# Reordering a four-stage pipeline of two transformer layers on five engines: one table load, two query steps and a drain step change places

## The chip, the cores and the metric

The kernel runs on one core of a Trainium2 chip. A core has TensorE (PE, matrix products and transposes, with its weight loads as PEld), VectorE (DVE), ScalarE (ACT), GpSimd (POOL) and SyncE (SP, which here only issues DMAs). Each engine works through its own list of instructions in order; semaphores tie the lists together. The metric is the time of one execution in microseconds (us), smaller is better.

## The reference, cut to what matters

Sixteen sequences of 128 tokens with 128 channels pass two layers. The first is a mixture of three experts whose input is the normalised tokens, an attention over a context of 120 rows, and a condition vector; the second is a block with windowed self-attention, top-16 cross-attention to the same context, and a gated MLP, each behind a modulated layer norm.

```python
nx = layer_norm(x); ev = softmax(nx Wq (ctx Wk)^T / sqrt(128)) (ctx Wv)
c = concat(nx, ev, cond)
routed = sum_e softmax(c router)_e * (silu(c e_w1[e]) e_w2[e])
x = x + sigmoid(silu(c gate_w1) gate_w2) * (routed out_w)          # x1
h = ln(x) * (1 + sc1) + sh1                                        # h1T
x = x + g1 * (window_attention(h) w_so)                            # xA
h = ln(x) * (1 + sc2) + sh2                                        # h2T
s = (h w_q) (ctx w_k)^T / sqrt(8)         # 16 heads, 120 keys     # S
x = x + g2 * ((softmax over the 16 largest s) (ctx w_v) w_co)      # x3
h = ln(x) * (1 + sc3) + sh3                                        # h3T
x = x + g3 * ((silu(h w_a) * (h w_b)) w_m2)                        # x4
```

## The kernel before, in words

The work is cut into 8 pairs of sequences (2 x 128 tokens). A pair needs four turns of one loop: `iterations` (L256 to L260) writes out 11 turns, and in turn i the pairs i, i-1, i-2 and i-3 are at stages 0 to 3. The list `live` names the stages present: turns 0 to 2 fill the pipeline, turns 3 to 7 have all four stages, turn 8 has stages 1 to 3, turn 9 has 2 and 3, turn 10 has 3 alone. Every engine has its own `body(i, live)` that writes out by hand in which order it takes the steps of these stages; that order is the schedule, and no planner stands behind it. All is fp32.

The steps around the change, by what is handed on:

- Mixture (stage 1). PE computes the experts' outputs with `experts_out` (L1320), ACT copies a part out with `z_copy` (L933), DVE mixes them in `experts` (L684, L687) and adds gate and residual in `residual` (L697), then `stats` (L645). The gate's tanh is `gate_tanh` (L1048, L1051) on ACT. POOL's `normalise` (L438 to L449) turns the statistics into z1, PE transposes z1 (`turned`, L1276), ACT modulates it into h1T (`modulated`, L886), PE's `window_qk` makes window queries and keys, ACT writes k1T (L965), and SP spreads k1T into the block-diagonal kbd1 with 16 DMAs (L341 to L349), for which the next `window_scores` on PE wait.
- Window attention (stage 2, begun at the end of stage 1). DVE's `window_shift` (L737) takes a maximum and subtracts it, four times for a pair; ACT takes the exponentials (L1056), PE transposes. Its residual gives xA, its norm z2.
- Queries (stage 2). PE transposes z2, ACT modulates it into h2T (L889) with `modulated(2, ...)`, PE multiplies with wq, ACT copies with `queries_copy` (L1058) into qcT, PE makes eight blocks of scores with `cross_scores` (L1389; each on 32 of the array's 128 rows), ACT copies each into S with `scores_copy` (L948, L953).
- Top 16 (stages 2 and 3). For each of the eight blocks DVE's `top16` (L656) takes two rounds of MAX8 and MATCH_REPLACE8, POOL's `shift` (L467) subtracts the row maximum, ACT's `exps` (L909) takes the exponential, POOL's `keep_top` (L486) keeps the 16; for the sums POOL's `shift_top` (L476), ACT's `exps_top` (L913), DVE's `softmax_sum` (L673), POOL's `widen` (L494).
- Cross-attention's end (stage 3). PE's `probs_T` (L1283) transposes the eight blocks, ACT's `pcT_copy` (L898) copies them, PE's `cross_values` (L1300) multiplies with the values and then transposes the widened shares, ACT's `oc_copy` (L917) copies, POOL's `divide` (L503) multiplies, PE multiplies with wco, ACT's `gated(2, ...)` makes y2T, PE turns it back, DVE's `x_after_cross` (L767) makes x3, POOL normalises to z3, ACT modulates to h3T.
- Gated MLP (stage 3). PE's `swiglu_in`, ACT's `silu_a` and `linear_b`, POOL's `swiglu` (L462), PE's product with wm2, ACT's `gated(3, ...)`, PE's `turned`, DVE's `x_after_swiglu` (L773, L776), the store by SP.

An `ACT_TABLE_LOAD` stands where ACT goes from one family of functions to another: in a full turn before the first silu of the mixture, before the first exponential behind the tanh, before the first silu of the MLP and before the first exponential behind it. `keep_busy(n, count)` (L1224) issues `count` products of the identity that nobody reads. In the PE list the last steps of a turn wait for `x4_ok` in `probs_T(i3, 0)` (L1288).

Of the kernel before, what the change touches and what calls it, by code (L numbers as in the profile page):

```python
# [6 lines left out]
def pixart_layers_kernel(nc: bass.Bass, I, out: bass.AP):  # L7
# [46 lines left out]
    with ctx:  # L54
# [355 lines left out]
        def _(pool):  # L410
# [101 lines left out]
            def body(i, live):  # L512
# [26 lines left out]
                if 3 in live:  # L539
                    shift(i3, 1, 3)  # L540
                    shift_top(i3, 1)
                    keep_top(i3, 1, 2)
                    keep_top(i3, 1, 3)
                    widen(i3, 1)
                    divide(i3, 0)
                if 1 in live:
                    pool.wait_ge(pe_z1, after(i1 - 1, 1))
                    normalise(mv1_ok, ln1_ok, z1_ok, x1, mv1, ln1, z1, EPS1, i1)
                if 2 in live:
                    shift(i2, 0, 0)  # L550
# [38 lines left out]
        def _(dve):  # L589
# [188 lines left out]
            def body(i, live):  # L778
                i1, i2, i3 = i - 1, i - 2, i - 3
                if 2 in live:  # L780
                    window_shift(i2, 2)
                    window_shift(i2, 3)
                if 3 in live:
                    top16(i3, 1, 1)
                if 1 in live:
                    if live == range(2):
                        fold()
                    router_max(i1)
# [18 lines left out]
                if 3 in live:  # L807
                    softmax_sum(i3, 1)
                if 1 in live:
                    experts(i1, 1)  # L810
                    residual(i1)
                    stats(x1_ok, st1_ok, mv1_ok, x1, st1, mv1, i1)
                if 2 in live:
                    top16(i2, 0, 0)
# [24 lines left out]
                if 3 in live:  # L839
                    x_after_swiglu(i3)  # L840
# [5 lines left out]
        def _(act):  # L846
# [216 lines left out]
            def body(i, live):  # L1063
# [49 lines left out]
                if 1 in live:  # L1113
                    gate_tanh(i1)
                if 1 in live:
                    z_copy(i1, 0)
# [4 lines left out]
                if 3 in live:  # L1121
                    exps_top(i3, 1)
                    exps(i3, 1, 2)
                if 2 in live:
                    act.wait_ge(modw_ok, after(i2, 1))
                    act.wait_ge(pe_z2, after(i2, 1))
                    modulated(2, h2T_ok, h2T, 5, of_window)
                    queries_copy(i2)
                if 3 in live:
                    exps(i3, 1, 3)  # L1130
                    oc_copy(i3, 0)
                if 3 in live:
                    pcT_copy(i3, 4)
                    pcT_copy(i3, 5)
                if 2 in live:
                    scores_copy(i2, 0)
                if 3 in live:
                    pcT_copy(i3, 6)
                    pcT_copy(i3, 7)
                if 1 in live:  # L1140
# [4 lines left out]
                if 2 in live:  # L1145
                    scores_copy(i2, 1)
# [65 lines left out]
        def _(pe):  # L1212
# [87 lines left out]
            def cross_values(j, b):  # L1300
# [4 lines left out]
                for n in range(4):  # L1305
                    for gq in range(NG):
                        r = mm(ps[32 * gq:32 * gq + 32, 512 * OC_BANK[b]:512 * OC_BANK[b] + L],
                               vbdc[:, b * NG + gq, n, :], pcT[:, 4 * gq + n, :], n == 0, n == 3)
                pe.wait_ge(rcw_ok, after(j, 2, b + 1))
# [202 lines left out]
            def body(i, live):  # L1512
# [59 lines left out]
                if 3 in live:  # L1572
                    cross_values(i3, 0)
                if 2 in live:
# [10 lines left out]
                if 3 in live:  # L1585
                    probs_T(i3, 6)
                    probs_T(i3, 7)
                if 1 in live:
                    pe.wait_ge(t2_ok, after(i1, 2, 1))
                    if live == range(2):  # L1590
                        keep_busy(2, 14)
                    turned(2, z1, z1_ok, i1).then_inc(pe_z1, 1)
                if 3 in live:
                    cross_values(i3, 1)
                if 1 in live:
                    if live == range(2):
                        pe.wait_ge(mods_ok, N_MODS)
                    window_qk(i1)
                if 3 in live:
# [3 lines left out]
                if 2 in live:  # L1603
                    cross_scores(i2, 3)
                    cross_scores(i2, 4)
                    cross_scores(i2, 5)
# [78 lines left out]
```

## Time and profile before

| | us |
|---|---|
| median of three runs | 512.56 (511.09, 513.58, 512.56) |
| the profiled execution's own time | 512.59 |
| its span, first to last instruction | 510.8 |
| PE busy | 426.6 (84%) |
| DVE busy | 369.5 (72%) |
| ACT busy | 338.7 (66%) |
| POOL busy | 268.9 (53%) |
| mean granted TensorE clock | 0.872 of full |

The span is what the trace covers; 1.8 us of the execution's own time lie around it. "Busy" counts an engine's instructions, not its waits, and a matmul's end is modelled. A granted clock of 1.00 is 2.4 GHz, 0.50 is 1.2 GHz; a value between is a mean over a stretch with both. In a list of waits "A <- B" means that A's engine sat idle and the event that released it came from B. In a timeline a row is a run of like instructions with its start, its length, and in brackets the idle time of the engine before it.

### The profile page before, as it was taken

How to read it: one execution, taken by the hardware profiler on the slowest of the kernel's cores; microseconds unless marked ns; L12 is line 12 of the kernel's file. 1: busy time of each engine (PE TensorE's matmuls, PEld its weight loads, DVE VectorE, ACT ScalarE, POOL GpSimd, SP SyncE). 2: the span in 40 equal slices, each digit the busy share in tenths (PEclk: the TensorE clock that was granted, in tenths of full speed). 3: DMA queues.
4: the chain of work that ended last, by engine and by line, in shares of the span. 5: the costliest groups of instructions: out<-in, count | busy, mean ns of one | idle time of the engine just before them, and what ended most of it. 6: DMA issues, size and time to landing. Idle time of an engine off the chain costs nothing.

```text
span 510.8 us, 12106 instructions
## 1 busy us (share of the span) xinstructions
PE 426.6 (84%) x3729; PEld 313.0 (61%) x3729; DVE 369.5 (72%) x1976; ACT 338.7 (66%) x801; POOL 268.9 (53%) x436
## 2 busy tenths in 40 slices
PE   6996897898888888989989798988898975876475
PEld 6785573577466746775669466955685554534353
DVE  1222549879897989896979699969796989485800
ACT  2254655577898679966797689767985783456324
POOL 5203115454766376646664577456737674556532
PEclk9699896689999999997899799978997898559559
DMA  8200001010101010101010101010010001000000
GB/s 245 92 0 23 20 1 34 23 28 2 33 22 40 3 31 23 39 2 32 23 28 15 31 11 26 28 31 10 22 44 1 9 23 55 0 2 10 10 2 11
DMA packets 21034, 13.86 MB, mean 27 GB/s; under 512 B 6100, under 2 KB 20490, under 8 KB 20970
## 3 DMA queue, kind: packets, MB, share of 16 engines
q1 hardware_dynamic: 18370, 9.67, 7.1%
q0 software_dynamic: 592, 2.03, 1.2%
q10 hardware_dynamic: 2008, 1.38, 1.0%
q8 instruction: 30, 0.49, 0.4%
q14 instruction: 34, 0.28, 0.2%
HBM read 6.06 MB, written 1.05 MB: 14 GB/s over the span
## 4 chain that ended last, share of the span: by engine, by line
PE 46%; DVE 15%; ACT 15%; issue 13%; POOL 8%; DMA 1%; SPq 1%; POOLq 0%; ACTq 0%; DVEq 0%
PE ps L1216 36%; PE ps L1219 10%; DVE S L664 3%; DVE Sb L671 3%; DVE top L661 2%; ACT u L945 2%; DVE top L667 2%; ACT E_ L911 2%; POOL E_ L472 2%; DVE st L650 1%; POOL ln L445 1%; ACT L1017 1%; POOL z L448 1%; ACT sa L939 1%; DMA rowt<-in_L_xcond_e_b 1%
## 5 line engine op out<-in xcount | busy, mean ns | idle before, releaser
L491 POOL TENSOR_TENSOR E_<-E_,Sb 128x480 f32<-128x480 f32 x64 | 76.8, 1206 | 51.2 <-ACT E_ L911 48.6
L472 POOL TENSOR_TENSOR E_<-S,top 128x480 f32<-128x480 f32 x64 | 63.9, 999 | 31.0 <-DVE top L661 30.6
L661 DVE MAX8 top<-S 128x8 f32<-128x120 f32 x256 | 52.7, 268 | 26.9 <-ACT S L953 26.9
L671 DVE MATCH_REPLACE8 Sb<-top,S 128x120 f32<-128x120 f32 x256 | 65.6, 268 | 0.0
L664 DVE MATCH_REPLACE8 S<-top,S 128x120 f32<-128x120 f32 x256 | 65.6, 268 | 0.0
L1219 PE MATMUL ps<-ident,E_ 128*120 128x128 f32 (+1 forms) x262 | 50.2, 341 | 11.6 <-ACT ocu L920 9.3
L1219 PEld LDWEIGHTS ps<-ident,E_ 128*120 128x120 f32 (+1 forms) x262 | 39.5, 172 | 26.4 <-ACT ocu L920 11.9
L667 DVE MAX8 top<-S 128x8 f32<-128x120 f32 x256 | 53.1, 270 | 0.0
L906 ACT COPY pcT<-ps 120x512 f32<-120x512 f32 x64 | 37.4, 589 | 10.7 <-PE ps L1219 10.6
L953 ACT ACTIVATE S<-ps 128x480 f32<-128x480 f32 x64 | 35.8, 577 | 12.4 <-PE ps L1216 11.7
L1216 PE MATMUL ps<-kbdc,qcT 32*128 32x480 f32 x128 | 42.0, 796 | 1.1 <-ACT qcT L1060 0.7
L911 ACT ACTIVATE E_<-E_ 128x480 f32<-128x480 f32 x64 | 37.5, 600 | 6.8 <-POOL E_ L472 6.8
L442 POOL TENSOR_SCALAR ln<-mv 128x2 f32<-128x2 f32 x32 | 7.2, 224 | 62.6 <-DVE mv L653 61.6
L465 POOL TENSOR_TENSOR u<-u,sa 128x256 f32<-128x256 f32 x32 | 23.0, 727 | 24.8 <-ACT u L945 23.3
L925 ACT ACTIVATE hT<-ps,modm 128x128 f32<-128x128 f32 x96 | 27.4, 367 | 11.2 <-PE ps L1216 11.2
L1216 PE MATMUL ps<-h3T,wm 128*128 128x256 f32 x128 | 32.3, 397 | 2.7 <-ACT h3T L889 2.1
L1219 PE MATMUL ps<-ident,z 128*128 128x128 f32 x64 | 17.6, 328 | 15.3 <-POOL z L448 14.7
L1216 PE MATMUL ps<-nxT,ew 128*128 128x256 f32 x96 | 29.7, 389 | 0.0
L1216 PEld LDWEIGHTS ps<-h3T,wm 128*128 128x128 f32 x128 | 24.4, 200 | 7.8 <-issue 2.7
L1216 PE MATMUL ps<-evT,ew 128*128 128x256 f32 x96 | 28.5, 379 | 0.0
L1216 PE MATMUL ps<-ew2o,hT 128*128 128x128 f32 x192 | 24.1, 275 | 0.2 <-ACT prT L1046 0.2
L1216 PE MATMUL ps<-pcT,vbdc 120*32 120x128 f32 x512 | 21.0, 315 | 3.4 <-ACT pcT L906 3.4
(215 smaller groups left out, 1042.9 us busy)
## 6 DMA issues: line engine op xcount, KB each, us to landing
kbdc<-kcT SPq DMA_DIRECT2D x128, 7.5 KB
kbd<-k1T SPq DMA_DIRECT2D x112, 8.0 KB
ew<-in_L_xcond_e_w ACTq DMA_DIRECT2D x1, 1152.0 KB
xM<-xA SPq DMA_DIRECT2D x8, 128.0 KB, 2.1
xB<-xM SPq DMA_DIRECT2D x8, 128.0 KB
c<-in_ctx SPq DMA_DIRECT2D x8, 120.0 KB, 2.2
vcM<-vcA SPq DMA_DIRECT2D x8, 120.0 KB, 2.6
vcB<-vcM SPq DMA_DIRECT2D x8, 120.0 KB, 2.5
```

The source lines that it names most:

```text
L472: g.tensor_tensor(E_[:, b, h:h + 4, :], S[:, b, h:h + 4, :], top[:, b, h:h + 4, 0:1].to_broadcast([L, 4, LC]), ALU.subtract) \
L491: g.tensor_tensor(E_[:, b, h:h + 4, :], E_[:, b, h:h + 4, :], Sb[:, b, h:h + 4, :], ALU.mult) \
L661: v.max(top[:, b, h, 0:8], S[:, b, h, :]).then_inc(max1_ok, 1)
L664: v.match_replace(S1[:, h % 4, :], top[:, b, h, 0:8], S[:, b, h, :], GONE).then_inc(rep1_ok, 1)
L667: v.max(top[:, b, h, 8:16], S1[:, h % 4, :]).then_inc(max2_ok, 1)
L671: v.match_replace(Sb[:, b, h, :], top[:, b, h, 8:16], S1[:, h % 4, :], GONE).then_inc(rep2_ok, 1)
L906: a.copy(pcT[:, 4 * c:4 * c + 4, :], bank(PCT_BANK[t], LC).rearrange("p (h t) -> p h t", h=4)) \
L911: a.activation(E_[:, b, 4 * c:4 * c + 4, :], E_[:, b, 4 * c:4 * c + 4, :], ACT.Exp).then_inc(E_ok, 1)
L925: a.activation(hT[:, 2 * e + c, b, :], bank(E_BANK[e], C, TP * c + L * b, TP * c + L * b + L), ACT.Silu, bias=of_mix(f"EB{2 * e + c}", b)) ...
L953: a.mul(S[:, b, 4 * c:4 * c + 4, :], bank(SC_BANK[t], L, 0, 4 * LC) .rearrange("p (h k) -> p h k", k=LC), SC1).then_inc(S_ok, 1)
L1216: return t_.matmul(o, l, r, start=start, stop=stop)
L1219: return t_.transpose(o, x, ident[0:x.shape[0], 0:x.shape[0]])
```

## The change

It changes only orders, and adds one small filler:

- ACT: `exps(i3, 1, 2)` moves up to right behind `gate_tanh`, in front of the two `z_copy`, so that the table load happens there. `modulated(2)` now follows `z_copy(i1, 1)` directly; `oc_copy(i3, 0)` and `exps(i3, 1, 3)` stand between it and `queries_copy`; `exps_top(i3, 1)` comes behind `queries_copy`. `scores_copy(i2, 0)` moves ahead of `pcT_copy(i3, 5)`, `scores_copy(i2, 1)` ahead of `modulated(1)`.
- POOL: `keep_top(i3, 1, 2)` ahead of `shift_top(i3, 1)`; `widen(i3, 1)` behind the normalisation to z1.
- DVE: `softmax_sum(i3, 1)` behind the mixture, the residual and its statistics, which now run in a row. `window_shift` 2 moves from the start of a turn to the end of the turn before, ahead of `x_after_swiglu`. In turn 9 `x_after_swiglu` moves into turn 10, behind `top16(i3, 1, 1)`.
- PE: the transposition of the shares leaves `cross_values` and becomes `shares_of_cross`; `cross_values(i3, 1)` goes ahead of the transposition of z1 and its shares behind it. `cross_scores` 3 goes between `probs_T` 6 and 7, `cross_scores` 4 and 5 go ahead of the product with wco. In turns 2 to 8 five `keep_busy` products stand ahead of `cross_values(i3, 1)`.

```diff
@@ -538,14 +538,15 @@
                     normalise(mv2_ok, ln2_ok, z2_ok, xA, mv2, ln2, z2, EPS1, i2)
                 if 3 in live:
                     shift(i3, 1, 3)
+                    keep_top(i3, 1, 2)
                     shift_top(i3, 1)
-                    keep_top(i3, 1, 2)
                     keep_top(i3, 1, 3)
-                    widen(i3, 1)
                     divide(i3, 0)
                 if 1 in live:
                     pool.wait_ge(pe_z1, after(i1 - 1, 1))
                     normalise(mv1_ok, ln1_ok, z1_ok, x1, mv1, ln1, z1, EPS1, i1)
+                if 3 in live:
+                    widen(i3, 1)
                 if 2 in live:
                     shift(i2, 0, 0)
                 if 3 in live:
@@ -778,10 +779,11 @@
             def body(i, live):
                 i1, i2, i3 = i - 1, i - 2, i - 3
                 if 2 in live:
-                    window_shift(i2, 2)
                     window_shift(i2, 3)
                 if 3 in live:
                     top16(i3, 1, 1)
+                    if live == range(3, DEPTH):
+                        x_after_swiglu(i3 - 1)
                 if 1 in live:
                     if live == range(2):
                         fold()
@@ -804,12 +806,11 @@
                     top16(i3, 1, 3)
                 if 1 in live:
                     experts(i1, 0)
-                if 3 in live:
-                    softmax_sum(i3, 1)
-                if 1 in live:
                     experts(i1, 1)
                     residual(i1)
                     stats(x1_ok, st1_ok, mv1_ok, x1, st1, mv1, i1)
+                if 3 in live:
+                    softmax_sum(i3, 1)
                 if 2 in live:
                     top16(i2, 0, 0)
                 if 0 in live:
@@ -836,7 +837,8 @@
                         conditions()
                 if 1 in live:
                     window_shift(i1, 1)
-                if 3 in live:
+                    window_shift(i1, 2)
+                if 3 in live and live != range(2, DEPTH):
                     x_after_swiglu(i3)
 
             iterations(body)
@@ -1112,38 +1114,39 @@
                     pcT_copy(i3, 2)
                 if 1 in live:
                     gate_tanh(i1)
+                if 3 in live:
+                    exps(i3, 1, 2)
                 if 1 in live:
                     z_copy(i1, 0)
                 if 3 in live:
                     pcT_copy(i3, 3)
                 if 1 in live:
                     z_copy(i1, 1)
-                if 3 in live:
-                    exps_top(i3, 1)
-                    exps(i3, 1, 2)
                 if 2 in live:
                     act.wait_ge(modw_ok, after(i2, 1))
                     act.wait_ge(pe_z2, after(i2, 1))
                     modulated(2, h2T_ok, h2T, 5, of_window)
+                if 3 in live:
+                    oc_copy(i3, 0)
+                    exps(i3, 1, 3)
+                if 2 in live:
                     queries_copy(i2)
                 if 3 in live:
-                    exps(i3, 1, 3)
-                    oc_copy(i3, 0)
-                if 3 in live:
+                    exps_top(i3, 1)
                     pcT_copy(i3, 4)
+                if 2 in live:
+                    scores_copy(i2, 0)
+                if 3 in live:
                     pcT_copy(i3, 5)
-                if 2 in live:
-                    scores_copy(i2, 0)
-                if 3 in live:
                     pcT_copy(i3, 6)
                     pcT_copy(i3, 7)
+                if 2 in live:
+                    scores_copy(i2, 1)
                 if 1 in live:
                     act.wait_ge(pe_z1, after(i1, 1))
                     act.wait_ge(pe_v1, after(i1 - 1, 1))
                     act.wait_ge(modi_ok, after(i1, 1))
                     modulated(1, h1T_ok, h1T, 2, of_in)
-                if 2 in live:
-                    scores_copy(i2, 1)
                 if 3 in live:
                     oc_copy(i3, 1)
                 if 2 in live:
@@ -1306,6 +1309,8 @@
                     for gq in range(NG):
                         r = mm(ps[32 * gq:32 * gq + 32, 512 * OC_BANK[b]:512 * OC_BANK[b] + L],
                                vbdc[:, b * NG + gq, n, :], pcT[:, 4 * gq + n, :], n == 0, n == 3)
+
+            def shares_of_cross(j, b):
                 pe.wait_ge(rcw_ok, after(j, 2, b + 1))
                 back_to(bank(OC_BANK[b], C, L, 2 * L), rcw[:, :, :].rearrange("p h d -> p (h d)")).then_inc(pe_o2, 1)
 
@@ -1571,6 +1576,7 @@
                     gate_T(i1)
                 if 3 in live:
                     cross_values(i3, 0)
+                    shares_of_cross(i3, 0)
                 if 2 in live:
                     pe.wait_ge(y1T_ok, after(i2, 2))
                     pe.wait_ge(h2T_ok, after(i2, 2))
@@ -1584,26 +1590,30 @@
                     cross_scores(i2, 2)
                 if 3 in live:
                     probs_T(i3, 6)
+                if 2 in live:
+                    cross_scores(i2, 3)
+                if 3 in live:
                     probs_T(i3, 7)
                 if 1 in live:
                     pe.wait_ge(t2_ok, after(i1, 2, 1))
-                    if live == range(2):
-                        keep_busy(2, 14)
+                    keep_busy(2, 14 if live == range(2) else 5)
+                if 3 in live:
+                    cross_values(i3, 1)
+                if 1 in live:
                     turned(2, z1, z1_ok, i1).then_inc(pe_z1, 1)
                 if 3 in live:
-                    cross_values(i3, 1)
+                    shares_of_cross(i3, 1)
                 if 1 in live:
                     if live == range(2):
                         pe.wait_ge(mods_ok, N_MODS)
                     window_qk(i1)
+                if 2 in live:
+                    cross_scores(i2, 4)
+                    cross_scores(i2, 5)
                 if 3 in live:
                     pe.wait_ge(ocT_ok, after(i3, 2))
                     pe.wait_ge(pcT_ok, after(i3, 8))
                     mm(bank(6, C, 0, TP), wco[:, :], flat(ocT)).then_inc(pe_y2, 1)
-                if 2 in live:
-                    cross_scores(i2, 3)
-                    cross_scores(i2, 4)
-                    cross_scores(i2, 5)
                 if 3 in live:
                     turned(7, y2T, y2T_ok, i3).then_inc(pe_y2t, 1)
                 if 0 in live:
```

## Rows read from the trace of the kernel before

**Rows 1.** Windows by turn, turns 4 to 6: length, busy of PE, PEld, DVE, ACT, POOL, PEclk, DMA.
```profile
154.96:206.98 52.02, 44.57 (x450) 33.15 (x452) 45.35 (x243) 41.52 (x100) 32.49 (x53) 1.00 0.09 24
206.98:260.79 53.81, 48.34 (x450) 35.94 (x452) 45.41 (x243) 41.53 (x100) 32.65 (x53) 0.90 0.09 23
260.79:312.76 51.97, 46.49 (x450) 34.51 (x452) 45.23 (x243) 41.52 (x100) 32.42 (x53) 0.93 0.09 23
```

**Rows 2.** All waits of the execution: who waited for whom, total, times, longest.
```profile
DVE top L661 <- ACT S L953: 26.9, 8, 6.7
```

**Rows 3.** Timeline of ACT in turn 6.
```profile
276.69 0.46 ACT L1051 ACTIVATE th<-ps,gb2h 128x256 f32<-128x256 f32 x1
...
280.06 0.27 ACT L935 COPY zb<-ps 128x128 f32<-128x128 f32 x1 [0.81 <-PE ps L1216]
280.34 1.28 ACT L915 ACT_TABLE_LOAD   x1
281.64 0.42 ACT L915 ACTIVATE tops<-tops 128x256 f32<-128x256 f32 x1
...
282.45 0.79 ACT L889 ACTIVATE h2T<-ps,modw 128x128 f32<-128x128 f32 x2
284.10 0.47 ACT L1060 ACTIVATE qcT<-ps,cols 128x256 f32<-128x256 f32 x1 [0.85 <-PE ps L1216]
```

**Rows 4.** Timeline of PE in turn 6.
```profile
279.86 0.38 PE L1219 MATMUL ps<-ident,z 128*128 128x128 f32 x2
...
281.40 0.33 PE L1219 MATMUL ps<-ident,rcw 128*128 128x128 f32 x1
283.39 0.67 PE L1216 MATMUL ps<-h2T,wq 128*128 128x256 f32 x2 [1.66 <-ACT h2T L889]
...
286.42 1.98 PE L1216 MATMUL ps<-kbdc,qcT 32*128 32x480 f32 x6
...
290.08 0.64 PE L1219 MATMUL ps<-ident,z 128*128 128x128 f32 x2
...
299.92 0.67 PE L1219 MATMUL ps<-ident,z 128*128 128x128 f32 x2 [1.06 <-POOL z L448]
```

**Rows 5.** Timeline of DVE in turn 6.
```profile
280.51 0.34 DVE L687 SCALAR_TENSOR_TENSOR t<-ps,pr,zb 128x128 f32<-128x128 f32 x1
...
289.02 0.84 DVE L661 MAX8 top<-S 128x8 f32<-128x120 f32 x4 [3.56 <-ACT S L953]
```

**Rows 6.** Timeline of PE in turn 4, the turn at full clock.
```profile
175.43 0.38 PE L1219 MATMUL ps<-ident,z 128*128 128x128 f32 x2
...
178.96 0.67 PE L1216 MATMUL ps<-h2T,wq 128*128 128x256 f32 x2 [1.66 <-ACT h2T L889]
...
181.53 1.08 PE L1216 MATMUL ps<-kbdc,qcT 32*128 32x480 f32 x6
182.54 1.09 PE L1219 MATMUL ps<-ident,E_ 128*120 128x128 f32 x8
184.84 0.67 PE L1219 MATMUL ps<-ident,z 128*128 128x128 f32 x2 [1.21 <-POOL z L448]
185.44 1.08 PE L1216 MATMUL ps<-pcT,vbdc 120*32 120x128 f32 x32
...
194.14 0.67 PE L1219 MATMUL ps<-ident,z 128*128 128x128 f32 x2 [0.95 <-POOL z L448]
```

**Rows 7.** A window inside turn 6 with the low clock; columns as in rows 1.
```profile
286.00:288.00 2.00, 2.00 (x9) 0.59 (x7) 0.00 (x0) 0.59 (x1) 1.83 (x6) 0.50 0.49 134
```

**Rows 8.** Timeline of SP's queue in turn 6.
```profile
293.85 11.74 SPq L344 DMA_DIRECT2D kbd<-k1T  x16
```

**Rows 9.** Timeline of PE and DVE in the drain, turns 9 and 10.
```profile
453.35 2.91 PE L1216 MATMUL ps<-kbdc,qcT 32*128 32x480 f32 x4
...
493.53 3.41 PE L1216 MATMUL ps<-ident 128*128 128x128 f32 x18
...
470.34 0.42 DVE L776 TENSOR_TENSOR x<-ps,x 128x256 f32<-128x256 f32 x1 [5.23 <-PE ps L1219]
```

More of the change, by code:

```diff
@@ L1127, in body @@
                     modulated(2, h2T_ok, h2T, 5, of_window)
+                if 3 in live:
+                    oc_copy(i3, 0)
+                    exps(i3, 1, 3)
+                if 2 in live:
                     queries_copy(i2)
                 if 3 in live:
-                    exps(i3, 1, 3)
-                    oc_copy(i3, 0)
-                if 3 in live:
+                    exps_top(i3, 1)
                     pcT_copy(i3, 4)
-                    pcT_copy(i3, 5)
                 if 2 in live:
@@ L1137, in body @@
                 if 3 in live:
+                    pcT_copy(i3, 5)
                     pcT_copy(i3, 6)
                     pcT_copy(i3, 7)
+                if 2 in live:
+                    scores_copy(i2, 1)
                 if 1 in live:
```

## The prediction, before the changed kernel had run

> **What bounds the kernel now.** I read the windows by turn first, then the list of waits, then the timelines of single engines in one turn. A full turn takes 52 to 54 us, and no engine is busy in all of it: DVE leads with 45.4, PE follows with 44.6 to 48.3 [rows 1]. The three turns do the same work and differ by TensorE's clock: 1.00 in turn 4, 0.90 and 0.93 in turns 5 and 6. So two things cost: waits between engines, and a clock at its lower level.
>
> The largest wait of DVE is for the first block of cross scores, 26.9 us in 8 turns [rows 2]. In turn 6 DVE sits 3.56 until 289.02, so it had ended the mixture's statistics at 285.46 [rows 5]. The way to those scores, backwards: the three score products start at 286.42, the product with wq at 283.39 after PE had idled 1.66 [rows 4], because h2T came at 282.45 [rows 3]. Yet the z2 that h2T is made of was turned at 279.86 [rows 4]. Between lie a table load of 1.28 and two exponentials of another stage [rows 3]. The reader is to see a step that was ready at about 280.5 and ran two microseconds later, behind work that was not its own.
>
> PE's idling has a second price. In turn 6 the clock stands at 0.50, its lower level of 1.2 GHz, in the stretch behind that gap [rows 7], and the same three products take 1.98 instead of the 1.08 of turn 4 [rows 4, 6]. From z2 to z3 (the transpositions at 279.86 and 299.92) turn 6 needs 20.06, turn 4 18.71: this stretch costs 1.35 [rows 4, 6]. It stands in four turns, 5 to 8. Turn 5 is 1.84 longer than turn 6 because of a second low stretch behind z3 [rows 1]; that one stands in three turns, 5, 7 and 8.
>
> **The change part by part.** All clock times are those of turn 6.
>
> *Table load and h2T.* The tanh ends at 277.15 [rows 3]. Load and one exponential (0.6, taken as long as its two neighbours need) end at 279.0. The second copy of the mixture got its data at 280.06 [rows 3], so the load now lies in a wait and costs nothing; without that cover it would cost 1.28. h2T follows that copy and z2's transposition, at about 280.5, two microseconds earlier. The Trainium skill, "ScalarE: Activation LUTs", section "What ACT_TABLE_LOAD costs", adds about 1.38 us of draining to a load of 1.283; here the next activation starts 1.30 behind the load's start [rows 3], so the trace agrees with the load and shows no draining behind it. The sum goes by the row.
>
> *wq and qcT.* PE finishes the shares at 281.73 [rows 4], which now ends last, so wq starts at 281.7 instead of 283.39. From wq to the scores turn 6 takes 3.03 [rows 4]. At least 0.67 for the product and 0.47 for qcT remain [rows 3, 4]; with an exponential and the copy of the cross output in front of qcT and two transposition steps beside it I take 1.4, near the low end because the wait for that copy goes away. Scores start at 283.1, 3.3 earlier. DVE got its block 2.60 behind their start at the low clock [rows 4, 5]; with 1.08 for 1.98 it is 1.7, so 284.8.
>
> *DVE in a row.* Mixture, residual, statistics and the sum run from 280.51; the same instructions ended at 285.46 with a wait among them [rows 5], so DVE is free at 285.0 to 285.46. I take 285.2: scores and DVE arrive together, and the 3.56 of idling goes. What is late next is the path over z1.
>
> *z1.* PE now has in front of it: three score blocks 1.08, two `probs_T` 1.09, `cross_values` 1.08 [rows 6]; a fourth score block alone, 0.73 (two took 2.91 at the low clock [rows 9], so 1.45 for one, and half of that at the full clock); five fillers, 0.95 (5/9 of 3.41 [rows 9], halved for the full clock); 0.2 of waits for copies: 5.1 in all, so z1 is turned at 288.2. POOL has z1 ready by then, since `widen` now stands behind it; `widen` and the early `keep_top` cost nothing, as POOL waits there for ACT.
>
> *z1 to z3.* Turn 4 takes 9.30 [rows 6]. `cross_values`, 1.08, no longer follows z1, but h1T must be waited for anyway; two score blocks ahead of wco add about 0.9, which eats the slack that DVE had at x3. I take 9.2, bounds 8.5 and 10.2. So z3 comes at 297.4, 17.54 behind z2: 1.17 less than turn 4, 2.52 less than turn 6. The 16 DMAs behind k1T, 11.74 of issue [rows 8], begin earlier by about as much and stay just hidden. Behind z3 ACT and PE run as before.
>
> *Turn's end.* `window_shift` 2 fills DVE's wait for y3T, and turn's start is PE's, gapless until the shares; cost and gain nothing. Turns 0 to 2: a filler more and an earlier score copy, between +1.0 and -0.5, taken as 0.
>
> *Drain.* In turn 9 DVE idles 5.23 before the MLP's residual [rows 9]; the top 16 of turn 10 move in front, so at most 5.2 come off. Against it stands the lone fourth block in turn 9, 1.45 at low clock [rows 9], which makes z3 and all behind it later; PE's first `probs_T` of turn 10 and SP's store, with the load of xB queued behind it, wait for that residual. Bounds -5.2 and +1.5; I take -2.0, nearer the middle because POOL's list, not DVE, then leads to the last `cross_values`.
>
> *The sum.* Six turns (3 to 8) by 1.17: -7.0. The first low stretch goes in four turns by 1.35: -5.4, since PE's gaps of 1.66 ahead of it go. New gaps arise later in the turn, before y2T and before z3, so I charge one second stretch more, +1.8. Drain -2.0. Together -12.6 from the profiled execution's own 512.59 (span 510.8 and 1.8 around it; the median of the runs is 512.56, the same): **500.0 us**. The clock is the weakest term: turn 4 had the same gap as turn 6 and stayed at 1.00 [rows 1, 6], so the same work meets a low stretch in one turn and not in another, and rivals A and B have their chances from that. The Trainium skill, "TensorE: Matmul & The Clock Gate", section "What's actually happening", says that the observation of PE's activity runs freely and isn't aligned with the kernel; turns 4 and 6 agree with it.
>
> **Rivals.**
>
> *A, more: no low stretch at all.* -7.0, -5.4, also -5.4 for the second one in three turns (1.8 each), -2.0: 492.8. For it speaks a denser PE between 281 and 289; against it the new gaps.
>
> *B, slower: the low clock meets the longer work in front of z1.* If the clock is at 1.2 GHz from the scores on, the 5.1 become 9.8 (1.98, 2.18, 2.16, 1.45, 1.9 and 0.2), and z1 comes at 292.9, 2.8 later than 290.08 [rows 4]; against a turn like 4 that is 4.2. A mean of 3.3 lost in such a turn stands against 1.8 won in another; with the drain's 2.0 it decides from three turns of six. In four turns, as many as had the first stretch before: 4 x 3.3 - 2 x 1.8 - 2 = +7.6, 520. Against it: PE no longer starves just ahead of that stretch.
>
> *C, no change: z1 is the new wait.* If the lone block, the copies and the fillers hold z1 back 1.2 longer, the k1T DMAs and y2T come no earlier than in turn 4, and the turns keep their length; the first stretch's 5.4 is then given back by two or three more of the second kind and little is left but the drain: 511.
>
> *D, the draining.* By the page named above the exponential would end at 280.4, the second copy at 281.3, wq 0.9 later; as a mechanism of this kernel that is 6 x 0.9: 505.4. The load's row speaks against it.
>
> **How the numbers follow.** Forecast 0.59 (its own range 495 to 506, from the bounds of z1 to z3 and of the drain), A 0.15, B 0.10, C 0.13, D 0.03. A measurement of this kernel tells about 0.5%, 2.6 us, from no change. Forecast, A, D and the lower edge of C make faster 0.79; the rest of C and B's mildest end make same 0.12; slower 0.09. The range 490 to 512 leaves out most of B, the upper edge of C and the lower edge of A, under 0.2.
>
> **What would show it.** In the changed profile: a table load behind the tanh with the copies unmoved; h2T's start at most 0.8 behind the start of z2's transposition; PE's 1.66 gone; DVE's wait for S below 0.5 in turns 3 to 8; z2 to z3 at 17.5; the clock at 1.00 where the first stretch was. A z1 more than 9 behind z2, or a clock of 0.50 in front of it, proves B or C. In the drain: no DVE idling before top 16 of turn 10.

## The result, and the profile after

The changed kernel takes 500.35 us (median of 4 runs, 493.19 to 503.63), the kernel before 512.95 (4 runs): ratio 0.9673, 95% interval 0.9573 to 0.9773. The medians are of all runs, while a ratio here is taken from the fast runs alone (two of these four), so it isn't the quotient of the medians. The forecast was 500.0. Run again later beside other kernels it took 502.48 (6 runs, 497.38 to 508.02) against 511.08 for the kernel before, ratio 0.9832 (0.9761 to 0.9902), an interval that doesn't exclude a gain of less than 2%. By the medians its gain is 9 to 13 us; ten runs of one program spread over 15 us, and a few us between two kernels mean nothing by themselves. What follows rests on stretches of the trace that repeat to about 0.01 us where the clock is 1.00.

The profiled execution takes 498.60 us, span 496.8, mean granted clock 0.917 (before 512.59, 510.8, 0.872). The same three turns as [rows 1], by the windows view: length, busy of PE, PEld, DVE, ACT, POOL, PEclk, DMA share, GB/s.

```profile
204.84:257.68 52.84, 48.09 (x461) 35.71 (x462) 45.82 (x244) 41.33 (x100) 32.62 (x53) 0.97 0.09 24
257.68:307.54 49.86, 45.97 (x460) 34.34 (x462) 45.72 (x244) 41.20 (x100) 32.60 (x53) 1.00 0.09 25
307.54:359.03 51.49, 47.78 (x460) 35.77 (x462) 45.73 (x244) 41.31 (x100) 32.64 (x53) 0.97 0.09 24
```

At the same clock of 1.00, turn 5 here and turn 4 before, PE works more (45.97 against 44.57, from the fillers and the lone block) and DVE as much, yet the turn takes 49.86 instead of 52.02. Of these 2.16, 1.4 are a pause of PE that lies in the window of turn 4 before, dealt with below; the rest is the change. The next rows say where. ACT in turn 6, from the timeline:

```profile
273.58 0.46 ACT L1053 ACTIVATE th<-ps,gb2h 128x256 f32<-128x256 f32 x1
274.06 1.28 ACT L913 ACT_TABLE_LOAD   x1
275.36 0.60 ACT L913 ACTIVATE E_<-E_ 128x480 f32<-128x480 f32 x1
...
276.95 0.27 ACT L937 COPY zb<-ps 128x128 f32<-128x128 f32 x1 [0.34 <-PE ps L1219]
277.23 0.81 ACT L891 ACTIVATE h2T<-ps,modw 128x128 f32<-128x128 f32 x2
```

The load sits right behind the tanh and the next exponential starts 1.30 behind the load's start. The second copy of the mixture still waits 0.34 for PE: the load was hidden whole. PE in the same turn:

```profile
276.75 0.38 PE L1222 MATMUL ps<-ident,z 128*128 128x128 f32 x2
...
278.45 0.60 PE L1219 MATMUL ps<-h2T,wq 128*128 128x256 f32 x2
...
280.04 1.08 PE L1219 MATMUL ps<-kbdc,qcT 32*128 32x480 f32 x6
281.05 0.65 PE L1222 MATMUL ps<-ident,E_ 128*120 128x128 f32 x4
281.74 1.07 PE L1219 MATMUL ps<-kbdc,qcT 32*128 32x480 f32 x2
282.74 0.65 PE L1222 MATMUL ps<-ident,E_ 128*120 128x128 f32 x4
283.23 1.28 PE L1219 MATMUL ps<-ident 128*128 128x128 f32 x10
284.44 1.08 PE L1219 MATMUL ps<-pcT,vbdc 120*32 120x128 f32 x32
285.45 0.44 PE L1222 MATMUL ps<-ident,z 128*128 128x128 f32 x2
...
287.90 1.07 PE L1219 MATMUL ps<-kbdc,qcT 32*128 32x480 f32 x4
288.91 0.70 PE L1219 MATMUL ps<-ocT,wco 128*128 128x256 f32 x2
290.22 0.68 PE L1222 MATMUL ps<-ident,y2T 128*128 128x128 f32 x2 [0.61 <-ACT y2T L897]
...
294.70 0.67 PE L1222 MATMUL ps<-ident,z 128*128 128x128 f32 x2 [0.61 <-POOL z L448]
```

Against [rows 4, 6]: the wait of 1.66 ahead of the product with wq is gone, and PE has no gap from z2 (276.75) to z1 (285.45). Score blocks that stand directly behind one another are called a group here; each uses 32 rows of its own. One block alone, two and three together take 1.07, 1.07 and 1.08: a block more in the same group costs nothing, a group more costs 1.0. z2 to z1 is 8.70 and z2 to z3 17.95, to within 0.01 in every turn from 3 to 7. DVE and POOL beside it:

```profile
280.03 1.06 DVE L707 TENSOR_TENSOR x<-dl,x 128x256 f32<-128x256 f32 x1
...
282.40 0.78 DVE L662 MAX8 top<-S 128x8 f32<-128x120 f32 x4
...
290.99 0.43 DVE L772 TENSOR_TENSOR x<-ps,xB 128x256 f32<-128x256 f32 x1 [0.91 <-issue]
```
```profile
279.61 1.20 POOL L491 TENSOR_TENSOR E_<-E_,Sb 128x480 f32<-128x480 f32 x1 [0.56 <-ACT E_ L913]
280.77 0.64 POOL L506 TENSOR_TENSOR ocT<-ocu 128x128 f32<-128x128 f32 x1
```

DVE no longer waits for scores in turns 3 to 8: the list of waits of the whole execution has 2.4 us instead of 26.9 [rows 2], in turns 2 and 9.

```profile
DVE top L662 <- ACT S L955: 2.4, 2, 1.3
```

It now waits 0.91 ahead of x3, where it had no wait in turns 3 to 8 before; its row of turn 6 there:

```profile
296.68 0.41 DVE L771 TENSOR_TENSOR x<-ps,xB 128x256 f32<-128x256 f32 x1
```

The add that forms x1 takes 1.06 where it took 0.42 before; more of that below.

Where the 14.0 us between the two profiled spans lie, by the starts of PE's transpositions:

| stretch | before | after | difference |
|---|---|---|---|
| start to z2 of turn 3 | 123.42 | 124.18 | +0.8 |
| z2 to z3, turns 3 to 8 | 117.67 | 108.70 | -9.0 |
| z3 to the next z2, six times | 193.44 | 194.41 | +1.0 |
| z2 to z3, turn 9 | 22.50 | 18.18 | -4.3 |
| z3 of turn 9 to the end | 53.77 | 51.33 | -2.4 |

Not all that a stretch behind z3 has beyond 31.9 us is the clock. PE also pauses once, in the middle of a run of like products in turn 4, waiting for nothing that the profile shows:

```profile
216.12 0.49 PE L1219 MATMUL ps<-p1T,ones 128*32 128x64 f32 x18 [1.07 <-issue]
```

The kernel before has this pause in the same products of turn 3, at 164.51 with 1.20, so the two about cancel in the table. Nine of the fourteen profiled executions have one, of 0.96 to 1.58, in turn 3 or 4. Its cause stays open.

### The profile page after: what moved, and what is told of

Read it like the earlier page. It is cut to its first block, busy times and chain, and to the rows that moved or that the text cites. A ratio compares the mean times of both kernels' runs of the same rounds, so it can differ in the third digit from the quotient of the medians.

```text
span 496.8 us, 12239 instructions
## 1 busy us (share of the span) xinstructions
PE 425.4 (86%) x3799; PEld 315.7 (64%) x3799; DVE 371.8 (75%) x1976; ACT 336.9 (68%) x801; POOL 269.4 (54%) x436
## 4 chain that ended last, share of the span: by engine, by line
PE 61%; ACT 12%; issue 11%; POOL 7%; DVE 4%; DMA 1%; SPq 1%; ACTq 0%; POOLq 0%; DVEq 0%
PE ps L1219 47%; PE ps L1222 15%; ACT u L947 2%; ACT E_ L913 2%; POOL E_ L491 2%; POOL ln L445 1%; ACT L1019 1%; POOL E_ L472 1%; POOL z L448 1%; ACT S L955 1%; DMA rowt<-in_L_xcond_e_b 1%; ACT sa L941 1%; ACT P L1019 1%; SPq L299 1%; DVE S L665 1%
## 5 line engine op out<-in xcount | busy, mean ns | idle before, releaser
L1219 PE MATMUL ps<-kbdc,qcT 32*128 32x480 f32 x128 | 43.7, 639 | 3.3 <-ACT S L955 1.4
L1222 PE MATMUL ps<-ident,E_ 128*120 128x128 f32 (+1 forms) x262 | 42.6, 303 | 1.9 <-ACT pcT L908 1.3
L1222 PEld LDWEIGHTS ps<-ident,E_ 128*120 128x120 f32 (+1 forms) x262 | 34.2, 153 | 15.2 <-ACT pcT L908 12.1
L1219 PE MATMUL ps<-h3T,wm 128*128 128x256 f32 x128 | 34.3, 418 | 2.4 <-ACT h3T L891 2.1
L1219 PEld LDWEIGHTS ps<-h3T,wm 128*128 128x128 f32 x128 | 26.0, 212 | 7.9 <-issue 2.8
L742 DVE TENSOR_REDUCE m<-ps 128x8 f32<-128x512 f32 x32 | 21.8, 682 | 7.0 <-PE ps L1219 7.0
L1219 PE MATMUL ps<-u,wm 128*128 128x256 f32 x64 | 17.5, 422 | 9.5 <-POOL u L465 9.5
L1222 PE MATMUL ps<-ident,z 128*128 128x128 f32 x64 | 15.7, 309 | 10.5 <-POOL z L448 10.1
```

The costliest lines, as they stand in the source:

```text
L1219: return t_.matmul(o, l, r, start=start, stop=stop)
L1222: return t_.transpose(o, x, ident[0:x.shape[0], 0:x.shape[0]])
```

## The experiments

Each was timed in six runs beside the kernel before on the same chip (medians of before 511.08 to 512.51, 11 runs for each group). After itself was repeated in only one of these groups, so times of the others stand against it by way of the kernel before. The table has the stretches at full clock, from PE's timeline; "turn" is z2 to the next z2 in a turn at clock 1.00, "none" stands where no turn had that throughout, and "drain" is z3 of turn 9 to the end, at the clock that it had.

| kernel | z2 to z1 | z2 to z3 | turn | drain | median us | ratio (95%) |
|---|---|---|---|---|---|---|
| before | 9.41 | 18.71 | 50.62 | 53.77 | 512.95 | 1 |
| after | 8.70 | 17.95 | 49.87 | 51.33 | 500.35 | 0.9673 (0.9573 to 0.9773) |
| load late | 10.13 | 19.38 | 51.26 | 52.17 | 505.38 | 0.9837 (0.9770 to 0.9904) |
| ScalarE alone | 8.91 | none | none | 53.95 | 505.54 | 0.9883 (0.9842 to 0.9924) |
| no fillers | 8.42 | 17.67 | none | 50.10 | 501.66 | 0.9785 (0.9715 to 0.9854) |
| block back | 8.18 | 17.43 | 49.32 | 48.63 | 491.96 | 0.9602 (0.9548 to 0.9657) |
| block back, no fillers | 7.90 | 17.15 | 49.03 | 51.41 | 492.28 | 0.9598 (0.9550 to 0.9645) |
| sum between | 8.80 | 18.35 | 50.24 | 51.44 | 504.19 | 0.9862 (0.9809 to 0.9915) |
| residual back | 8.70 | 17.95 | 49.84 | 53.55 | 503.82 | 0.9845 (0.9793 to 0.9897) |
| wco first | 8.18 | 16.49 | 48.37 | 51.17 | 486.91 | 0.9520 (0.9473 to 0.9566) |
| exponential ahead | 8.02 | 16.31 | 48.20 | 48.57 | 481.27 | 0.9464 (0.9408 to 0.9521) |
| z3 ahead | 8.02 | 15.88 | 48.01 | 51.86 | 484.38 | 0.9455 (0.9389 to 0.9521) |

**Table load late.** After, with the load and its exponential back behind the mixture's second copy, ahead of h2T.

```diff
     gate_tanh(i1)
-    exps(i3, 1, 2)
     z_copy(i1, 0)
...
     z_copy(i1, 1)
+    exps(i3, 1, 2)
     ... h2T
```

> The changed kernel with the table load and the first late exponential moved back behind the second copy of the mixture, in front of h2T; all else stays. Theory (hiding the load in ScalarE's wait is what brings the queries forward): h2T starts 2.3 behind z2's transposition in place of 0.48, TensorE idles 1.5 or more in front of wq, DVE waits about 1.5 to 2 for S in turns 3 to 8, a turn at full clock grows from 49.86 to 51.0 to 51.8, and the time rises by 7 to 12 us. Rival (the load finds other slack, the gain came from the products' order): z2 to z3 grows by less than 0.5 and the time by less than 3.

ACT, then PE, in its turn 6:

```profile
279.30 0.27 ACT L937 COPY zb<-ps 128x128 f32<-128x128 f32 x1 [0.81 <-PE ps L1219]
279.58 1.28 ACT L913 ACT_TABLE_LOAD   x1
...
281.38 0.79 ACT L891 ACTIVATE h2T<-ps,modw 128x128 f32<-128x128 f32 x2
```
```profile
282.32 0.67 PE L1219 MATMUL ps<-h2T,wq 128*128 128x256 f32 x2 [1.35 <-ACT h2T L891]
```

The wait ahead of wq is back with 1.35, z1 comes 1.43 later and the turn is 1.39 longer. Without the load's new place the rest of the change makes a turn 0.64 longer than before (51.26 against 50.62); the load's place gives 1.39 and the whole 0.75. Two sizes were missed: DVE waits 0.80 for the scores in turn 6, not 1.5 to 2, and the time is 3 to 5 above after, not 7 to 12. Six turns at 1.39 are 8.3; but none of turns 3 to 7 has a low clock behind z3 in this execution, and the six ways from z3 to the next z2 are 4.5 shorter than after, by the clock and by the pause.

**ScalarE's order alone.** Before, with ACT's whole new list and nothing else of the change.

> The kernel before with ScalarE's new order alone; VectorE, GpSimd and TensorE keep their old order. Theory (the early table load is worth its time only together with the other engines' orders): GpSimd's widening of the top scores still stands behind the fourth top-keeping product, which now waits for an exponential that comes later, so ScalarE's exponential of the tops and with it VectorE's softmax sum, still between experts 0 and 1, come late. z1 is turned 10 to 11.5 us behind z2 in a turn at full clock (9.4 before, 8.70 after) and the turn takes 51.2 to 52.5 (50.62 before, 49.86 after); time 508 to 520. Rival (ScalarE's order is the whole gain): the turn at full clock takes 49.9 and the time is 498 to 503.

DVE, then PE, in its turn 6:

```profile
281.91 0.42 DVE L676 TENSOR_REDUCE lc<-tops 128x16 f32<-128x256 f32 x1 [1.73 <-ACT tops L915]
```
```profile
287.33 0.71 PE L1220 MATMUL ps<-ident,z 128*128 128x128 f32 x2 [2.79 <-POOL z L448]
287.97 1.94 PE L1217 MATMUL ps<-pcT,vbdc 120*32 120x128 f32 x32
```

The expected place was right and the size was not: DVE does wait for the tops between the experts, but z1 comes 8.91 behind z2, not 10 to 11.5, and the time is 505.54, below the 508 to 520 expected. The early queries take away more than this wait adds. The other engines' orders bring z1 only 0.2 earlier. What they remove is the idle time ahead of it: here PE sits 2.79 us, and behind the gap `cross_values` takes 1.94 instead of 1.08, the lower clock level. All six turns have it (clock 0.65 to 0.83 from z1 to z3), z2 to z3 is 19.04 to 20.17, and the time lies between before and after. It is a low clock as in rival B, but from the gap ahead of z1 on and not in the work in front of it, in a kernel where PE starves there.

**No fillers.**

```diff
-    keep_busy(2, 14 if live == range(2) else 5)
+    if live == range(2):
+        keep_busy(2, 14)
```

> The changed kernel without the five filler products of turns 2 to 8; nothing is left out of the computation. Theory (the closed gap behind z2, not the fillers, keeps TensorE at 2.4 GHz ahead of z1; the fillers only lengthen the way to z1 by 1.2 us, 283.23 to 284.44 in turn 6): z2 to z1 falls from 8.70 to about 7.5, z2 to z3 from 17.95 to 17.0 to 17.3, the clock stays at 1.00 between z2 and z1 in all of turns 3 to 8, and the time falls by 3 to 5 us against the changed kernel. Rival (the fillers hold the clock): a granted clock of 0.50 within 12 us behind z2 in at least two of turns 3 to 8, and a time equal to the changed kernel's or up to 8 us above.

PE in its turn 6:

```profile
282.86 1.08 PE L1219 MATMUL ps<-pcT,vbdc 120*32 120x128 f32 x32 [0.77 <-ACT pcT L908]
283.87 0.44 PE L1222 MATMUL ps<-ident,z 128*128 128x128 f32 x2
```

Gone are 1.21 us of fillers, and z1 comes 0.28 earlier, where the theory gave 1.2. From z2 to z1 the clock stays at 1.00 in turns 3 to 8, as it said. PE now waits for ACT's copy of the last transposed probabilities, which the fillers covered. In this execution every turn from 3 to 7 had a low stretch behind z3 (33.51 instead of 31.9), and the time is not shorter. Whether the fillers prevent that isn't shown: after has such stretches too, in three of five turns.

**The fourth block back beside the fifth and sixth.** `cross_scores(i2, 3)` goes from between the two `probs_T` to ahead of `cross_scores(i2, 4)`.

> The changed kernel with score block 3 back beside blocks 4 and 5, behind the window's keys. Theory (a lone block costs TensorE 1.0 in front of z1, as 281.74 to 282.74 in turn 6, and costs nearly nothing beside blocks of other rows): z2 to z1 falls from 8.70 to about 7.7, z2 to z3 from 17.95 to about 17.0, a turn at full clock from 49.86 to 49.0, the time by 4 to 6 us. Rival (VectorE, which waited only 0.91 at x3, or the 16 DMAs behind the window's keys hold the turn): z1 comes 1.0 earlier, but z3 by less than 0.4, and the time falls by less than 2.

PE in its turn 6, and later in that turn:

```profile
280.70 0.65 PE L1222 MATMUL ps<-ident,E_ 128*120 128x128 f32 x4 [0.51 <-ACT pcT L908]
...
285.87 1.08 PE L1219 MATMUL ps<-kbdc,qcT 32*128 32x480 f32 x6
```

The block alone cost 1.00; half of that had covered a wait for ACT, 0.51, which now shows. z1 comes 0.52 earlier, and the block costs nothing at its new place, 1.08 for three as 1.07 for two. DVE has to wait nowhere for it. z1 and the turn gain half of what the theory gave (0.55 a turn, 3.3 in six), the time more (8 to 10 below after). In the two profiled executions, 5.5 apart, 2.7 lie in the drain, where nothing was edited. So the time says little of this edit's size. Both edits together:

> After, with the fourth block back beside the fifth and sixth, and without the five fillers. Theory (the fillers lie in the wait for ScalarE's copy of the last transposed probabilities and cost only what goes beyond it): z1 is turned 7.8 to 7.9 behind z2 instead of 8.18, a turn at full clock takes 49.0; time 489 to 491 if the low clock stretches stay as in the kernel with the block back. Rival (the fillers pay by the clock): without them a stretch at 1.2 GHz stands behind z3 in five or six turns, 1.6 each, instead of in three or fewer, and the time is 493 to 497.

z1 at 7.90 and the turn at 49.03, as the theory gave them. The time, 492.28, can't be told from 491.96, and by the clock neither theory is borne out: its turns differ from one another.

**VectorE's sum between the experts.** `softmax_sum(i3, 1)` goes back between `experts(i1, 0)` and `experts(i1, 1)`.

> After, with VectorE's softmax sum back between experts 0 and 1. Theory 1 (the add that forms x1 takes 1.06 instead of 0.42 because GpSimd's top-keeping product runs beside it): the sum waits for the tops, which puts the add behind that product, so the add takes 0.42 again. Theory 2 (VectorE has slack here, since x3 waits about 0.9 for TensorE): the sum's wait of about 1.4 makes the turn at full clock at most 0.6 longer, 49.86 to 50.5; time 499 to 504. Rival to 1 (the add is slow because of what stands ahead of it on VectorE itself): it stays at 1.06. Rival to 2 (VectorE's order is what sets the turn, and putting mixture and residual in a row was worth its full wait): the turn takes 51.2 or more, time 507 or more.

DVE in its turn 6:

```profile
285.11 0.42 DVE L677 TENSOR_REDUCE lc<-tops 128x16 f32<-128x256 f32 x1 [1.72 <-ACT tops L918]
...
287.25 0.42 DVE L707 TENSOR_TENSOR x<-dl,x 128x256 f32<-128x256 f32 x1
...
296.28 0.42 DVE L772 TENSOR_TENSOR x<-ps,xB 128x256 f32<-128x256 f32 x1 [0.18 <-issue]
```

Both theories hold: the add takes 0.42 once it stands clear of POOL's product, and DVE's wait of 1.72 costs the turn only 0.37, because the wait ahead of x3 shrinks from 0.91 to 0.18.

**The residual of turn 9 back in turn 9.** `x_after_swiglu` of that pair again ends DVE's list of turn 9.

> The changed kernel with the MLP's residual of turn 9 back in turn 9. Theory (moving it was worth the 2.0 that I took, the rest of the 7.4 won in the drain is the clock): DVE idles 4 to 6 us before that residual again, the way from turn 9's z3 to the end grows from 51.3 to 53 to 54, and the time rises by 1 to 3 us. Rival 1 (the move is most of the drain's gain): the way grows to 56 and more, the time rises by 5 to 7. Rival 2 (POOL's list leads anyway and the move is worth nothing): 51.3, no change.

DVE's wait ahead of that residual, in after and then in the experiment:

```profile
460.63 0.42 DVE L777 TENSOR_TENSOR x<-ps,x 128x256 f32<-128x256 f32 x1 [3.70 <-PE ps L1222]
```
```profile
463.72 0.42 DVE L777 TENSOR_TENSOR x<-ps,x 128x256 f32<-128x256 f32 x1 [7.20 <-PE ps L1220]
```

The turns are untouched and the drain is 2.2 longer; the wait is longer than the 4 to 6 expected. Over all profiled executions: the three with the residual early (before, ScalarE alone, this one) have a drain of 53.55 to 53.95, the eleven with it late 48.57 to 52.31, median 51.41. The step is worth 2.2 by this edit and 2.4 by the two groups, which differ in other edits too; the eleven alone spread over 3.7.

**wco ahead of the three blocks.** The block is back, and the three stand behind the product with wco.

```diff
     window_qk(i1)
-    cross_scores(i2, 3); cross_scores(i2, 4); cross_scores(i2, 5)
     mm(bank(6, C, 0, TP), wco, ocT)
+    cross_scores(i2, 3); cross_scores(i2, 4); cross_scores(i2, 5)
```

> After, with the fourth block of cross scores back beside the fifth and sixth, and the product with wco ahead of the three. Theory (z1 to z3 runs over ocT, wco, y2T and x3, and the score blocks stand in it): x3 comes 0.4 earlier than with the blocks ahead, since VectorE is free by then, z1 to z3 takes 8.8 to 8.9 instead of 9.25, a turn at full clock 48.9 instead of 49.3; time about 489.5. Rival (VectorE then waits for the scores of these blocks, or ocT is late): z1 to z3 stays at 9.25 or grows, time 492 or more.

PE, then DVE, in its turn 6:

```profile
285.20 0.59 PE L1219 MATMUL ps<-ocT,wco 128*128 128x256 f32 x2
285.73 1.08 PE L1219 MATMUL ps<-kbdc,qcT 32*128 32x480 f32 x6
286.74 0.44 PE L1222 MATMUL ps<-ident,y2T 128*128 128x128 f32 x2
```
```profile
287.90 0.41 DVE L772 TENSOR_TENSOR x<-ps,xB 128x256 f32<-128x256 f32 x1
```

The direction was right and the size too small: z1 to z3 falls from 9.25 to 8.31, since the blocks now lie in PE's wait for y2T (0.61 before, none now). DVE comes to x3 without any wait: it is DVE that sets x3 now. The kernel ran a second time beside after itself:

> The kernel with the fourth score block back and wco ahead of the three blocks, once more, beside after. Theory (the turn at full clock is 48.37 against 49.86, 1.49 less in six or seven turns): 9 to 13 below after of the same batch, 484 to 490. Rival (the earlier difference was the clock's and the chip's): under 5 below after.

> After, unchanged, so that it stands beside the next two on one chip. Its first four runs gave 493.2 to 503.6; with z2 to z3 at 17.95 in every turn and the low clock stretch behind z3 as the only thing that varies (1.6 to 1.7 in two to four turns, and about as much once more in fill and drain), the median should lie between 496 and 503. If it lies below 493, the order of the score blocks was not worth what the earlier runs say.

486.79 us (480.91 to 489.84; ratio 0.9526, 0.9442 to 0.9610) against 502.48 for after, so 15.7 less, more than the 9 to 13 expected and more than the turns explain (six or seven times 1.49). The two profiled executions show what else differs: of the 27.1 between their spans 9.8 lie from z2 to z3 in turns 3 to 8, 8.6 ahead of turn 3's z2 and 6.7 behind z3, and the last two are no part of the edit. z2 to z3 of after repeated: 17.95.

**The late exponential ahead.** In that kernel ACT takes `exps(i3, 1, 3)` ahead of `oc_copy(i3, 0)`, so that POOL's product is over before DVE comes to the add.

> The same kernel with ScalarE's exponential for the fourth top-keeping product ahead of the copy of the cross output, so that this product runs on GpSimd before VectorE comes to the add that forms x1. Theory (VectorE has no wait left between the mixture and x3 in this kernel, so what the add loses beside GpSimd's product is on the path): the add takes 0.42 to 0.65 instead of 1.05, and z2 to z3 shrinks by as much, from 16.49 to 15.9 to 16.1; the turn at full clock 47.8 to 48.0 and the time 483 to 486. Rival 1 (the slow add is hidden as in after): z2 to z3 stays at 16.4 to 16.5. Rival 2 (the add is slow for another reason than GpSimd's neighbour): it stays at 1.05.

DVE, then POOL, in its turn 6 (z2 at 271.77):

```profile
275.06 0.45 DVE L707 TENSOR_TENSOR x<-dl,x 128x256 f32<-128x256 f32 x1
...
284.41 0.42 DVE L772 TENSOR_TENSOR x<-ps,xB 128x256 f32<-128x256 f32 x1
```
```profile
274.02 1.22 POOL L491 TENSOR_TENSOR E_<-E_,Sb 128x480 f32<-128x480 f32 x1
...
284.93 1.20 POOL L491 TENSOR_TENSOR E_<-E_,Sb 128x480 f32<-128x480 f32 x1
286.21 0.23 POOL L442 TENSOR_SCALAR ln<-mv 128x2 f32<-128x2 f32 x1
```

The add takes 0.45, and DVE is at x3 12.64 behind z2 instead of 13.25. But z3 gains only 0.18: another of POOL's products, 1.20 from 284.93 on, stands ahead of z3's normalisation, which waits for it to 286.21. So z2 to z3 misses the 15.9 to 16.1 expected, and 0.18 in six turns is 1.1. At 481.27 us this kernel has the lowest median of the study, but not by much: the kernel without this edit had runs from 480.91 to 489.84 beside it. The last run moves that product behind the normalisation:

> The kernel with the exponential ahead, and GpSimd's first top-keeping product of the next stage behind the normalisation of z3 instead of ahead of it. Theory (with VectorE 0.6 earlier at x3, z3 came only 0.17 earlier because this product of 1.20 held GpSimd until 286.21): the normalisation starts 0.4 to 0.5 earlier, z2 to z3 takes 15.8 to 15.9 instead of 16.31, a turn at full clock 47.7 to 47.8 and the time 478 to 481. Rival (what stands behind z3 waits for the 16 transfers behind k1T, which the row of TensorE already shows with 1.27 of idle time, or for the product that now comes later): z3 comes earlier but z3 to the next z2 grows by as much from 31.89, and the time stays at 480 to 483.

PE's largest wait in it, from the waits of the whole execution (total, times, longest):

```profile
PE ps L1219 <- DMA kbd<-k1T: 10.5, 7, 2.3
```

z3 comes 0.43 earlier, as the theory says, and z3 to the next z2 grows to 32.13 where 31.89 stood, as the rival says: PE now waits 10.5 us for the 16 transfers behind k1T (6.7 with the exponential ahead, 1.7 in after). The turn gains 0.19, and the time, 484.38, can't be told from 481.27. By these waits the transfers are what to look at next; no run moves them.

## Why the prediction was right, and which of its terms were not

The total was right, 500.0 against 500.35 and 502.48, and the path that it named, from the load over the queries to z1 and x3, is the one that the runs show. That the total came so close is luck in part. From z2 to z3 the forecast took 3.4 too much off (-12.4, measured -9.0), and turn 9's z2 to z3, to which it gave no term, brought -4.3. The 2.6 us that it took as enough to tell a change from none were too few: one program's runs spread over 15.

- **Table load and h2T:** right. h2T starts 0.48 behind z2's transposition (at most 0.8 was asked for), nothing waits for the load, and the run with the load late shows its price: 1.39 per turn. Rival D is out: the exponential starts 1.30 behind the load's start, with no draining between them.
- **wq to the scores:** right. 3.29 behind z2, forecast 3.24.
- **DVE in a row:** right that its wait of 3.56 goes, but it is free 5.65 behind z2 instead of 5.3: the add lost 0.64 beside POOL's product, which the prediction didn't look for.
- **z1:** the size failed. 8.70 behind z2, forecast 8.34. The lone block was sized by halving two blocks; blocks in one group run together, so one alone takes as long as three, 1.00. Nor was the 2.91 of [rows 9] a price of two side by side: those are the last two blocks, and the second waits for a copy of ACT (the pair takes 1.79 at full clock in turn 6 after). The fillers took 1.21 instead of 0.95. And of this PE work only a part was on the path: no fillers gives 0.28, no lone block 0.52, because PE then waits for ACT's copies.
- **z1 to z3:** 9.25, forecast 9.2. The "0.9 of score blocks ahead of wco" was the right price (0.94 with wco first). The "slack that DVE had at x3" was not there before, when DVE came to x3 without a wait; what the blocks eat is what DVE wins by the early scores, the 0.91 that it now waits.
- **The turn:** so z2 to z3 fell at full clock by 0.76 and not by 1.17, six times: -4.6 instead of -7.0.
- **The first low stretch:** -5.4 forecast, -4.4 in the profiled execution. Before it was 1.58, 1.35, 1.54 and 0.95 in turns 5 to 8, 5.4 in all; after, turns 3 to 7 have none and turn 8 has one of 0.99. Together with the turn this makes the table's -9.0. The reason given for it, that PE's gap of 1.66 goes, isn't shown: with the load late a gap of 1.35 is back in all six turns, and the stretch isn't.
- **One second stretch more:** right in number, +1.0 measured, +1.8 forecast. Of turns 3 to 7, low stretches stand behind z3 in 4, 6 and 7 after and in 5 and 7 before. One costs 1.6 (33.53 against 31.92 behind z3); the 1.8 was a difference of whole turns. Turn 8, z3 to the next z2, is 0.7 shorter than before.
- **The drain:** -2.0 forecast, -2.4 measured, 2.2 of it by the edit that takes the step back.
- **Turn 9's z2 to z3:** no term, -4.3 measured. Turn 9 has the query step as well, without a table load. There ACT had waited 4.02 for POOL ahead of `exps_top`, which stood in front of h2T and now stands behind `queries_copy`. DVE's wait for the first scores, before and after:

```profile
444.29 0.84 DVE L661 MAX8 top<-S 128x8 f32<-128x120 f32 x4 [6.75 <-ACT S L953]
```
```profile
434.05 0.84 DVE L662 MAX8 top<-S 128x8 f32<-128x120 f32 x4 [1.26 <-ACT S L955]
```

With ScalarE's order alone the stretch takes 16.45 in the one execution profiled, so that order is enough for it. The clock has a part too: before, it stood at 0.50 through it, as the windows of before show:

```profile
443.70:457.03 13.33, 10.86 (x55) 5.33 (x56) 10.63 (x69) 7.36 (x15) 5.43 (x10) 0.50 0.01 1
```

After, the corresponding window has 0.81:

```profile
436.00:445.47 9.47, 7.54 (x45) 2.99 (x46) 8.78 (x59) 5.97 (x13) 4.40 (x9) 0.81 0.00 0
```

How the 4.3 divide between step and clock stays open. The forecast charged the lone block at the lower clock there and missed that the step moved in six turns moves in the seventh too.

- **The rivals:** C would have shown z1 more than 9 behind z2; it stood at 8.70 in every turn. B did not happen in the changed kernel: the clock is 1.00 from z2 to z1 in turns 3 to 8. ScalarE's order alone shows a low clock near there, from the gap ahead of z1 on, behind PE's idle time and without more PE work. A failed because the stretch behind z3 stayed. Why that one falls in some turns and not in others stays open: no kernel here separates it, and one program shows it in different turns in different executions (turns 4, 6, 7, then 3, 4, 7 and part of 5).

## What to carry to other kernels

A step that is early on one engine pays only as far as the next engine's list is ready for it: after each gain look for the wait that comes forward, here ACT's copies, then DVE, then POOL's product, then the transfers. Filler work in front of a wait costs what goes beyond the wait, and taking it out gives back no more. Count a moved step in every turn that has it, the drain included, and take the price of a group of small products from the group, not from a share of it.

## What the runs showed of the hardware that was not expected

**DVE and POOL stop each other.** The x1 add, whose two inputs both lie in SBUF, takes 0.42 alone and 1.06 beside POOL's product. It ends 0.27 to 0.29 behind the end of that product whenever it was started: 281.09 behind 280.81 in after, 283.04 behind 282.75 with the load late (0.65 there), 275.51 behind 275.24 with the exponential ahead (0.45). What POOL starts while the add runs is late in turn, the divide with 0.64 instead of 0.46. The Trainium skill, "SBUF — State Buffer", section "Who interferes with whom", says that a DVE instruction with two SBUF inputs contends with a GpSimd instruction that reads SBUF; the traces agree, by the 1.06 against 0.42. Its rule there that the shared port pair is an exclusive lock fits these ends. The price decides only where DVE sets the end: hidden in after, 0.6 at x3 with wco first.

**From z2 to z3 more PE work did not lower the clock, and some idle gaps stood ahead of a fall.** After has 1.4 us more PE work in a turn than before, and in turns 3 to 7 no low stretch from z2 to z3. With ScalarE alone the gap of 2.79 ahead of z1 is followed by the lower level in all six turns; the 1.66 ahead of wq before was followed by it in four of six; the 1.35 with the load late in none of turns 3 to 7. In turn 8 after, the clock is at 0.50 to 0.54 from 394 on, behind gaps of 0.88 and 0.61. These are counts of single executions, not a rule, and they say nothing of the stretch behind z3.
